# Reordering TensorE, VectorE and ScalarE inside one block step of a projection pipeline

**Profiler page.** The page is one execution under the profiler, slowest core; times in us unless marked ns, Lnnn a source line. Parts: engine busy times, 40 slices in busy tenths (PEclk is TensorE's granted clock), DMA queues, the critical chain, the costliest instruction groups (busy, mean ns, idle before and its releaser), DMA issues. The chain is left out here.

```text
span 4650.5 us, 65472 instructions
## 1 busy us (share of the span) xinstructions
PE 4020.8 (86%) x20890; PEld 3001.3 (65%) x20890; DVE 3363.6 (72%) x8843; ACT 1881.3 (40%) x4065; POOL 3147.4 (68%) x3640
## 2 busy tenths in 40 slices
PE   4788898888888888888888888888867999999998
PEld 2566565656566565666666565656546888888887
DVE  2577777878777787878777787877745576777767
ACT  3244544535444453535444453544312233333332
POOL 1676766776767677676767677677737667777662
PEclk7699998999989898999989899999868999999999
DMA  4222222232222222322222323232223233333332
GB/s 172 92 80 88 86 83 91 79 98 84 93 85 90 79 95 81 93 87 92 85 89 78 96 78 99 77 100 84 88 83 116 91 122 108 111 120 116 122 94 83
DMA packets 187029, 440.71 MB, mean 95 GB/s; under 512 B 84072, under 2 KB 92648, under 8 KB 176368
## 3 DMA queue, kind: packets, MB, share of 16 engines
q1 hardware_dynamic: 180592, 420.40, 28.0%
q0 software_dynamic: 6144, 16.79, 1.1%
HBM read 394.15 MB, written 42.99 MB: 94 GB/s over the span
## 5 line engine op out<-in xcount | busy, mean ns | idle before, releaser
L639 PE MATMUL bank<-wo,ident 128*128 128x256 f32 x2398 | 745.5, 430 | 33.0 <-DVE XQ L847 32.9
L1442 DVE TENSOR_TENSOR e_hs<-e_g,e_hs 128x512 fp32r<-128x512 f32 x248 | 504.3, 2033 | 170.4 <-ACT e_hs L1326 170.4
L639 PEld LDWEIGHTS bank<-wo,ident 128*128 128x128 f32 x2398 | 468.1, 212 | 141.7 <-DVE XQ L847 50.3
L288 POOL TENSOR_TENSOR R<-R 128x128 f32<-128x128 f32 x128 | 84.1, 657 | 659.8 <-ACT R L423 659.8
L1203 POOL TENSOR_TENSOR e_w<-e_raw,e_one 128x2048 fp32r<-128x2048 f32 x75 | 295.2, 3937 | 254.8 <-PE dn L1283 247.6
L919 DVE SCALAR_TENSOR_TENSOR acc<-bank,taps,acc 128x256 f32<-128x256 f32 x768 | 369.6, 481 | 117.5 <-ACT acc L459 96.5
L454 ACT COPY uT<-bank 128x256 f32<-128x256 f32 x512 | 189.8, 371 | 610.8 <-PE bank L625 610.3
L625 PE MATMUL bank<-ident,UF 128*128 128x128 f32 x1024 | 225.8, 306 | 226.6 <-DVE UF L894 222.4
L1326 ACT CAST e_hs<-e_g 128x512 fp32r<-128x512 f32 x248 | 154.0, 621 | 628.5 <-DVE e_g L1440 628.5
L1264 PE MATMUL up<-e_xs,e_w 128*128 128x512 f32 x992 | 393.8, 397 | 13.4 <-issue 11.7
L633 PE MATMUL bank<-Gx,uT 128*128 128x64 f32 x1536 | 276.1, 307 | 143.5 <-ACT uT L454 136.0
(11 more groups left out here) (221 smaller groups left out, 10792.4 us busy)
## 6 DMA issues: line engine op xcount, KB each, us to landing
Gk<-gram_d SPq DMA_DIRECT2D x128, 1024.0 KB, 6.8
Gq<-gram_d SPq DMA_DIRECT2D x128, 1024.0 KB, 9.0
e_raw<-in_w SPq DMA_DIRECT2D x75, 1024.0 KB, 4.9
e_xr<-xg_d SPq DMA_DIRECT2D x23, 512.0 KB, 5.7
yg_d<-e_ys SPq DMA_DIRECT2D x23, 512.0 KB, 6.5
xg_d<-PN SPq DMA_DIRECT2D x15, 768.0 KB, 10.0
xT<-in_xT SPq DMA_DIRECT2D x17, 256.0 KB, 6.2
xt<-in_x SPq DMA_DIRECT2D x16, 256.0 KB, 6.3
```

The source lines that it names most:

```text
L639: mm(bank[1][:, 256:512], ident[:, :], wo[:, 0, :], start=True, stop=True)
L1442: tt(hs[:, f % 3, 1, :], g[:, f % 2, :], hs[:, f % 3, 0, :].bitcast(F32), ALU.subtract).then_inc(lo_in, 1)
```

**Timings so far.**

| what | value |
|---|---|
| median of 3 | 4663.3 us |
| the profiled execution, and its span | 4652.21 us, 4650.5 us |
| busy over the span: PE, DVE, ACT, POOL | 86%, 72%, 40%, 68% |
| granted TensorE clock over the span | 0.916 |
| stretch 1000 to 1200 us, of 200 us: PE, DVE, ACT busy | 174.68, 156.34, 94.23 us |
| stretch 80 to 100 us (tile 0's projections alone), of 20 us: PE, DVE, ACT busy | 11.40, 6.73, 6.25 us |
| its granted clock | 0.67 |
| idle of DVE before `conv` (L919), whole span | 117.5 us, of it 96.5 us released by `last_tap` (L459) |

**Computes.**

```python
def _forward(x, ...):                      # x: 4096 tokens x 256
    q, k, v = x @ Wq.T, x @ Wk.T, x @ Wv.T # 512, 512 and 1024 channels
    q, k, v = (silu(dw_causal_conv(m, w, b)) for ...)      # 4 taps
    a = sigmoid(x @ Wa.T + ba)             # forget factors, 8 heads x 128
    beta = sigmoid(x @ Wb.T + bb)          # one number per token and head
    def step(S, ins):                      # scan over the tokens
        err = einsum('bhk,bhkv->bhv', k_t, S) - v_t
        S = a_t * S - beta_t * k_t * err
        return S, einsum('bhk,bhkv->bhv', q_t, S)
    ...
    return (layernorm(o) * sigmoid(x @ Wg.T)) @ Wo.T
x = layernorm(x + _forward(x, ...))
x = layernorm(x + mixture_of_experts(x))   # 8 experts, best 2, and 8 shared
```

**Change tried.** In `pre_slot` of three engines the calls are put in another order; no call is added or taken out. The index of the slot is `s`.

```diff
 # ScalarE
+                if 13 <= s < 29:
+                    last_tap(u, s - 13)
                 if 14 <= s < 30:
                     silu(u, par, s - 14)
                 if 19 <= s < 23:
                     key(u, par, s - 15)
-                if 13 <= s < 29:
-                    last_tap(u, s - 13)
 # TensorE
+                if 13 <= s < 29:
+                    unit(u, s - 13)
                 if 18 <= s < 30:
                     spread_beta(u, s - 14)
-                if 13 <= s < 29:
-                    unit(u, s - 13)
 # VectorE
             def pre_slot(u, par, s):
+                if 19 <= s < 31:
+                    use_beta(u, par, s - 15)
                 if 14 <= s < 30:
                     conv(u, s - 14)
-                if 19 <= s < 31:
-                    use_beta(u, par, s - 15)
```

**Outcome.** Change in run time: +2.2%.

| | before | after |
|---|---|---|
| median | 4663.3 us | 4761.87 us (4758.31 to 4774.62) |
| profiled execution, span | 4652.21, 4650.5 us | 4761.87, 4760.1 us |
| granted TensorE clock, span | 0.916 | 0.895 |
| from the end of the first solve of the recurrence to the end of the last (512 slots) | 3301.5 us | 3418.5 us |
| first solve at | 121.6 us | 114.2 us |

The ratio of the times is 1.0224, with a 95% interval of 1.0189 to 1.026. The last three rows are counted from each trace's records of instructions and of the granted clock, which knows two levels, full (2.4 GHz) and half (1.2 GHz). They divide the loss: the slots take 117.0 us more and what stands before the first solve 7.4 us less, which makes 109.6 us; the spans differ by 109.6 us. Of the 117.0 us, 97 fall between the solves of slots 21 to 28 of the tiles, where half clock went from 172 to 373 us.

What follows compares the result with a forecast made beforehand. It took tile 0's projections to be bound by a serial chain of block steps and the other tiles' slots by the recurrence; 18 + 5 = 23 us off 4663.3 us gave 4640 us, range 4620 to 4663 us.

Steps and rivals of the forecast that it cites:

- tile 0's projections: Block steps before the first solve, a serial chain: 1.2 us off each of 15 periods, 18 us in all.
- VectorE's wait of 23.2 us for the last tap in the slots: Conv's wait in the slots of the fifteen other tiles should go; a fifth of it counted, 5 us.
- the reordering itself: In the slots: no work removed, TensorE's order only shifts a projection to the pause before the spread; no cost counted.
- case for a slower time: TensorE pauses longer before the next solve's transposes, its clock falls a hundredth or two: about 4685 us; slower, chance 0.10.

**Why the prediction was wrong.**

The forecast was 4640 us, 0.5% faster; the kernel took 4761.87 us, 2.1% more than before. The main cause of the measured outcome is TensorE's clock. Between the first and the last of the 512 solves of the recurrence it stood at 1.2 GHz, half clock, for 862 us instead of 646, and this part took 117.0 us longer.

How much of that the clock made is an estimate. At half clock four matmuls of the projection took 2.10 us instead of 1.04 to 1.14, so 216 us more of it cost at most 108 us. The executions of the kernel before, one program at granted clocks of 0.907 to 0.923, give less, 0.31 us for each microsecond of half clock, and the changed kernel with and without six more fillers a tile gives 0.36: 67 to 78 us. The other 39 to 50 us would be waits that the new orders bring at the same clock.

That the clock sets the time was shown with fillers alone, matmuls whose results nobody reads and that only fill TensorE's pauses. Six more a tile in the changed kernel, with no order touched, brought it from a ratio of 1.022 to 0.9966 (4639.65 us, half clock 505 us). With the fillers of three slots a tile taken out, the kernel before got slower with less work (ratio 1.0047, half clock 774 us).

Point by point:

- The forecast took tile 0's projections, which run before the first solve, for a serial chain from which the change takes 1.2 us a block, 18 us in all. The mechanism was right, the size was not: the first solve came 7.4 us earlier. The last blocks, at half clock, went from 5.45 to 3.9 us. In the four with forget factors ScalarE's table load of 1.28 us and silu came behind the last tap, and VectorE's multiplication by beta waited for silu (4.60 us in one of them); every second period there took 6.4 to 6.8 us, where the forecast had about 4 us and the kernel before 5.0 to 5.3, and the six periods from the sixth block's conv to the twelfth's took 1.9 us more than before.
- It had VectorE's wait of 23.2 us for the last tap in the slots go, and 5 us of it gained. The wait went, waits of 18.1 us for silu are new, and the gain drowned in the slots' loss.
- It put the reordering itself at nothing in the slots: no work is removed, and TensorE's order only shifts a projection to the pause before it. This is the step that failed: the sum has -5 us for the slots, and they took 117.0 us more. TensorE was taken as a sum of busy time, and where its matmuls lie was taken as free. Nor is its own order enough for the loss: with it alone the ratio was 1.0072, and with it put back in the changed kernel still 1.0198.
- One stretch shows the clock at work, from slot 25 to slot 28 of the seventh tile. Before, the wide projection stood directly ahead of the pause before the transposes; afterwards the spread of beta, 8 rows of the array, stood there and the pause was 0.65 instead of 0.45 us. Half clock then lasted 10.2 us instead of 3.4. The Trainium skill, "TensorE: Matmul & The Clock Gate", section "A second HAM failure mode: psum-queue depth-cycling", describes an engine that idles for short moments between groups of matmuls so often that its clock goes back and forth between the two levels. The trace agrees that the clock changes level with short pauses only: no pause in that stretch is over 0.8 us, TensorE is busy for 22.11 of 24.40 us, and its clock averages 0.79. Which pause does it isn't shown: with six more fillers a tile the same stretch ran at full clock, the pause of 0.65 us filled and the next one cut from 0.78 to 0.34 us, but others of 0.87 and 0.74 us were there.
- The forecast's case for a slower time had this very mechanism, a clock that falls by a hundredth or two: the fall was two hundredths of the span (0.916 to 0.895). It priced the case at 4685 us and gave slower a chance of 0.10. The rows could have warned: the kernel before had fillers in the very slots that the change reorders, and still a granted clock of only 0.94 from 1000 to 1200 us.

No single reordering accounts for the loss. ScalarE's alone is enough for one as large, but without it the other two still make nearly the same. Alone, TensorE's gave a ratio of 1.0072, VectorE's 0.9923, ScalarE's 1.028; TensorE's and VectorE's together 1.0193, and ScalarE's and VectorE's 1.0198. ScalarE's has a cost of its own beside the clock: with it and VectorE's one execution took 4745.73 us at a granted clock of 0.910, and the kernel before 4676.35 us at 0.909. One place where it costs is in the trace: where ScalarE takes the sigmoids, silu's table loads only after the last tap, and TensorE's pause before the state update grew from 0.39 to 1.02 us with ScalarE's order alone. But in the full change, undoing it in just those slots left the ratio at 1.0244, so it doesn't explain the full change. What stays open is which pause starts each fall of the clock, and why two small effects make a large one.

The 0.34% by which the changed kernel with six more fillers a tile beats the kernel before is not shown to be the new orders' doing. It ran at a higher clock (0.922 to 0.931 against 0.908 to 0.923 on the same chip). At nearly the same clock it was slower: 4666.72 us at 0.922 against 4636.12 us at 0.923. The kernel before was not tried with the six more fillers.

**What to carry to other kernels.**

Where a kernel keeps TensorE's clock up with fillers, a reordering also moves the pauses, and the fillers have to be set anew before the order is judged. Here the new order was 2.2% slower with the old fillers and 0.3% faster with six more a tile, both against the old order with its old fillers; a fair judgement would set the fillers anew for the old order too. Look at the granted clock of the stretch before adding up busy time. Half of the time at the lower level is the most that a lost clock can cost TensorE; here it cost about a third of it (0.31 and 0.36). Comparing executions of equal clock shows what a change costs beside the clock. Before moving a call ahead in an in-order queue, look for what now stands behind it: a table load that ran beside a wait can become a part of the chain.

**What the runs showed of the hardware.**

- Less matmul work took longer, and more took less. With the fillers of three slots a tile out, the kernel before took 4685.55 instead of 4659.92 us. With six more a tile, the changed kernel took 4639.65 instead of 4761.87 us, and TensorE's busy time from slot 25 to slot 28 of one tile fell from 22.11 us (98 matmuls) to 18.26 us (102).
- The clock fell to 1.2 GHz at 1572.90 us of the changed kernel after TensorE had been busy for 8.05 of 10.24 us at full clock with no pause over 0.8 us.
- One program's executions differ by their clock: 33 of the kernel before had granted clocks of 0.907 to 0.923, and took 0.31 us more for each microsecond of half clock.
- The effects of reorderings on the time weren't additive: TensorE's gave 0.7% and VectorE's -0.8% alone, 1.9% together.
